# Two-layer adapter and mixture-of-experts kernel: layer one's preparation placed in earlier stages, blocks without a POOL drain, and a combine with another order of loads

**Profiler page.** How to read it: one execution, slowest core, us unless ns; L and a number is a source line. 1 busy time by engine, 2 the same in 40 slices (tenths; PEclk the granted TensorE clock), 3 DMA queues, 4 the chain that set the end, 5 groups by cost and what they waited for, 6 DMA issues and landing times. The chain is left out here.

```text
span 747.0 us, 18335 instructions
## 1 busy us (share of the span) xinstructions
PE 573.4 (77%) x5428; PEld 443.6 (59%) x5429; DVE 401.6 (54%) x1362; ACT 384.9 (52%) x790; POOL 344.9 (46%) x395
## 2 busy tenths in 40 slices
PE   1688989665999346999999999977406999999800
PEld 0233544445999245566666666555306999999800
DVE  6137999951333211345686677655442555665523
ACT  0245876763666002456656565642105888888500
POOL 1264677740000103243576677634542777777700
PEclk9999999966999756999999999965556999999955
DMA  9600011112221570011122212202011222222146
GB/s 286 226 0 1 30 42 36 50 49 68 73 67 57 155 267 15 4 43 42 39 47 58 62 32 61 63 18 51 30 58 44 73 73 73 72 70 72 52 139 198
DMA packets 78360, 54.09 MB, mean 72 GB/s; under 512 B 25833, under 2 KB 71857, under 8 KB 77889
## 3 DMA queue, kind: packets, MB, share of 16 engines
q1 hardware_dynamic: 65728, 35.47, 16.8%
q0 software_dynamic: 6432, 13.25, 5.4%
q10 hardware_dynamic: 6112, 4.29, 1.9%
HBM read 30.36 MB, written 22.62 MB: 71 GB/s over the span
## 5 line engine op out<-in xcount | busy, mean ns | idle before, releaser
L1916 POOL DMA_INDIRECT y_dram<-x_y,x_to x72 | 72.3, 1005 | 38.0 <-DVE x_y L2026 35.9
L1151 POOL DMA_INDIRECT rows_dram<-u_row,u_slots x64 | 63.2, 988 | 55.3 <-DVE u_slots L1788 39.0
L1954 PE MATMUL x_py<-w,x_h 128*128 x576 | 77.0, 277 | 0.1
L1954 PEld LDWEIGHTS x_py<-w,x_h 128*128 128x128 f32 x576 | 70.8, 194 | 0.3 <-issue 0.3
L2015 DVE TENSOR_SCALAR x_h<-x_pc,x_bT 128x128 f32<-128x128 f32 x144 | 44.0, 347 | 49.9 <-PE x_pc L1942 49.7
L1249 PE MATMUL u_py<-u_hh,cwo 128*128 128x512 f32 x128 | 64.1, 595 | 0.0
L1984 ACT ACTIVATE x_held_w<-w 128x512 f32 x72 | 45.4, 630 | 32.1 <-PEq L1042 22.0
L1469 ACT ACTIVATE u_hh<-u_pz 128x512 f32<-128x512 f32 x64 | 36.7, 595 | 36.4 <-PE u_pz L1241 36.1
L1991 ACT ACTIVATE x_h<-x_pa,x_bT 128x128 f32<-128x128 f32 x144 | 45.3, 364 | 13.3 <-PE x_pa L1942 12.9
L1942 PE MATMUL x_pa<-x_xT,x_held_w 128*128 128x128 f32 x288 | 44.9, 279 | 0.0
L1942 PE MATMUL x_pc<-x_xT,x_held_w 128*128 128x128 f32 x288 | 44.8, 279 | 0.0
(11 more groups left out here) (326 smaller groups left out, 1476.1 us busy)
## 6 DMA issues: line engine op xcount, KB each, us to landing
x_xs<-rows_dram SPq DMA_DIRECT2D x72, 65.0 KB
w<-in_mw SPq DMA_DIRECT2D x2, 2048.0 KB, 12.8
f_y<-y_dram SPq DMA_DIRECT2D x16, 256.0 KB, 4.0
cwt<-in_cw SPq DMA_DIRECT2D x1, 2560.0 KB
xs_dram<-zero SPq DMA_DIRECT2D x1, 2304.0 KB, 16.5
e_xs<-xs_dram SPq DMA_DIRECT2D x36, 64.0 KB, 1.8
eo_dram<-e_y SPq DMA_DIRECT2D x36, 64.0 KB, 1.5
x_dram<-x SPq DMA_DIRECT2D x8, 256.0 KB
```

The costliest lines, as they stand in the source:

```text
L1151: pool.indirect_dma_start(rows_dram, bass.IndirectOffsetOnAxis(ap=slots[:, q, k, u:u + 1], axis=0), row[:, q, k, u, :], None).then_inc(sen ...
L1916: pool.indirect_dma_start(y_dram, bass.IndirectOffsetOnAxis(ap=to[t % R][:], axis=0), y[:, t % R, :], None).then_inc(sent[t % R], 16)
L1954: last = nc.tensor.matmul(py[q][:, 0:D], h[:, q, k * P:(k + 1) * P], w2[:, bass.ds(e * FF + k * D, D)], start=(k == 0), stop=(k == KF - 1))
```

**Starting point.**

| what | value |
|---|---|
| median of 3 runs | 746.68 us (744.07 to 749.97) |
| profiled execution | 748.73 us, span 747.0 us |
| mean granted TensorE clock | 0.872 of full |
| PE busy | 573.4 us (77%) |
| DVE, ACT, POOL busy | 401.6, 384.9, 344.9 us |

**Computes.**

```python
x = x + L0_ffn(L0_cond(x, lang))        # layer 0: adapter by language, layer norm, quantised gated FFN
x = x + L1_ffn(L1_cond(x, type))        # layer 1

def L1_cond(x, type_label):             # 5 typed experts, one for each sequence, 2 shared experts
    s0, s1 = dense(x, swi[0], swo[0]), dense(x, swi[1], swo[1])     # dense: relu(x @ wi) @ wo, 128 -> 512 -> 128
    eo = relu(x @ wi[type_label]) @ wo[type_label]
    gate_in = concat([eo[:, 0], s0[:, 0], s1[:, 0]])                # the first token of each sequence
    w = softmax(relu(gate_in @ g1) @ g2)
    return eo * w[:, 0] + s0 * w[:, 1] + s1 * w[:, 2]

def L1_ffn(x):                          # attention of 16 heads in each sequence, then top 2 of 8 experts
    x = x + attention(layernorm(x, ln1) @ w_qkv + b_qkv) @ w_o + b_o
    h = layernorm(x, ln2)
    topv, topi = top_k(h @ gate_w + gate_b, 2)
    moe = sum over the two choices of softmax(topv) * (relu(h @ W1[e] + b1[e]) @ W2[e] + b2[e])
    return x + moe
```

**Change tried.** Layer one's parameters are loaded by SyncE during layer 0; its constants are made on VectorE and GpSimd at the start of the typed experts; the shared experts' part of the gate and the biases' sums are computed at the end of the typed experts; `x1t` is loaded there too. Every block is opened with `no_gpsimd_drain=True`. The ids are p*32 + t instead of t*128 + p, so that `y_dram` is laid out by partition, and the combine issues all its loads at once on two queues, with stores on both. ScalarE runs one small exponential at layer one's start. The core of the diff:

```diff
-        with nc.Block() as block:
+        with nc.Block(no_gpsimd_drain=True) as block:          # in all six stages
...
@@ layer_zero, sync @@
                 sp.dma_start(cwt[:], a["cw"][:, 0:B_SWI, :]).then_inc(wo_loaded, 16)
+                for dst, src in ((prep.wraw[:], a["w_qkv"]), (prep.lng[:], a["ln1_g"]), (prep.lnb[:], a["ln1_b"]),
...
+                                 (b2[:], a["m_b2"].to_broadcast([P, E * D]))):
+                    sp.dma_start(dst, src).then_inc(wo_loaded, 16)
                 for b in range(NB):
                     store(b)
@@ layer_zero, gpsimd, scatter @@
+                    if p == 0:
+                        pool.tensor_copy(prep.x10[:], x1[:, 0, :])
@@ typed_experts, sync, after the first six tile loads @@
+                for i in range(NB):
+                    sp.dma_start(x1t[:, i * SB:(i + 1) * SB, :], x1_dram[i * W:(i + 1) * W, :].rearrange("(u p) d -> p u d", p=P))\
+                        .then_inc(xt_loaded, 16)
                 rolled(sp, step, TT, U, 2)
+                sp.wait_ge(xt_loaded, 16 * NB)
@@ typed_experts, tensor @@
+                def gate_first():
+                    pe.wait_ge(a_made, TT)
+                    pe.wait_ge(c_made, TT)
+                    pe.wait_ge(g_low, 1)
+                    for n, z in enumerate((pa[0], pc[0])):
+                        for k in range(KF):
+                            w, o = n * KF + k, z[:, k * B:(k + 1) * B]
+                            nc.tensor.matmul(o, cws[:, w, 0], xh[:], start=True, stop=False)
+                            nc.tensor.matmul(o, cws[:, w, 0], xl[:], start=False, stop=False)
+                            last = nc.tensor.matmul(o, cws[:, w, 1], xh[:], start=False, stop=True)
+                        last.then_inc(g_z, 1)
+                def gate_second(n):
+                    pe.wait_ge(gh_made, n + 1)
+                    for k in range(KF):
+                        last = nc.tensor.matmul(py[1][:, n * B:(n + 1) * B], cwo[:, n * KF + k], h[:, n, k * B:(k + 1) * B],
+                                                start=(k == 0), stop=(k == KF - 1))
+                    last.then_inc(g_summed, 1)
...
+                nc.tensor.transpose(py[0][:, 0:B], x10[:], ident[:]).then_inc(g_turned, 1)
                 turn(0, 0, 0)
                 turn(0, 1, 1)
+                pe.wait_ge(g_low, 1)
                 rolled(pe, step, TT, U, 1)
+                gate_first()
+                sums_of_biases()
+                gate_second(0)
+                turn_bias()
+                gate_second(1)
@@ typed_experts, vector: constants_made() has 26 small operations @@
+                dve.wait_ge(g_high, 1)
+                nc.vector.tensor_tensor(xl[:], py[0][:, 0:B], xh[:].bitcast(F32), ALU.subtract).then_inc(g_low, 1)
+                constants_made()
                 rolled(dve, step, TT, U, 1)
@@ layer_one, tensor, early(); the rest of it is now in typed_experts @@
                     pe.wait_ge(e0_loaded, 16)
-                    nc.tensor.transpose(pe_[:, 0:B], eo[:, 0, 0, :], ident[:])
...
+                    nc.tensor.transpose(pe_[:, 0:B], eo[:, 0, 0, :], ident[:]).then_inc(g_summed, 1)
                     pe.wait_ge(gT_made, 1)
                     for n in range(3):
                         last = nc.tensor.matmul(pf[:, 0:B], g1[:, n, :], gT[:, n, :], start=(n == 0), stop=(n == 2))
@@ layer_one, scalar @@
+                    act.activation(ge[:], half[:, 0:3], ACT.Exp).then_inc(exp_ready, 1)
@@ the ids @@
-                        last = nc.vector.tensor_scalar(idt[:, k], c[:, C_T:C_T + NT], part[:, 0:1], float(k * T), ALU.add, ALU.add)
+                        nc.vector.tensor_scalar(place[:, k:k + 1], part[:], float(NT), float(k * T), ALU.mult, ALU.add).then_inc(trash_made, 1)
...
+                        nc.vector.tensor_scalar(idt[:, k], c[:, C_T:C_T + NT], 1.0 / P, place[:, k:k + 1], ALU.mult, ALU.add)
@@ combine @@
-        y_view = y_dram[0:2 * T, :].rearrange("(k t p) d -> p k t d", k=2, p=P)
+        y_view = y_dram[0:2 * T, :].rearrange("(k p t) d -> p k t d", k=2, p=P)
...
             def _(sp):
-                for i in range(2):
-                    for k in range(2):
-                        sp.dma_start(y[:, i, k], y_view[:, k, i * SB:(i + 1) * SB, :]).then_inc(loaded[i], 16)
-                with sp.Fori(1, NB // 2) as j:
-                    for q in range(2):
-                        sp.wait_ge(o_made, 2 * j + q - 1)
-                        for k in range(2):
-                            sp.dma_start(y[:, q, k], y_view[:, k, bass.ds((2 * j + q) * SB, SB), :]).then_inc(loaded[q], 16)
+                for i in range(NB):
+                    sp.dma_start(y[:, i, 0], y_view[:, 0, i * SB:(i + 1) * SB, :]).then_inc(loaded[i], 16)
+                for i in range(0, NB, 2):
+                    sp.wait_ge(o_made, i + 1)
+                    sp.dma_start(out_view[:, i * SB:(i + 1) * SB, :], o[:, i]).then_inc(stored, 16)
             def _(act):
+                for i in range(NB):
+                    act.dma_start(y[:, i, 1], y_view[:, 1, i * SB:(i + 1) * SB, :]).then_inc(loaded[i], 16)
+                for i in range(1, NB, 2):
+                    act.wait_ge(o_made, i + 1)
+                    act.dma_start(out_view[:, i * SB:(i + 1) * SB, :], o[:, i]).then_inc(stored, 16)
```

More of the change, by code:

```diff
@@ L1 @@
+from collections import namedtuple
 from contextlib import ExitStack
@@ L52 @@
 HG = H // 4
+GW = D // HG
+NT = T // P
 LO = 32
+Prepared = namedtuple("Prepared", """rowT spread tile_of none half vs x10 wraw wgm lng lnb bcol bqk bkm bvr bv
+                      quad wo bo g1 g2 gT gw gwm gbias gb2 c wide base trash part idt
+                      trib oneb run trashi""")
 def adaln_ffn_moe_kernel(nc, a, out):
@@ L99, in adaln_ffn_moe_kernel @@
         y_dram = nc.dram_tensor("y_dram", (2 * T + XR * P, D), F32, kind="Internal").ap()
+        rowT = sb("p_rowT", [P, NT], I32)
+        spread = sb("p_spread", [P, P])
+        tile_of = sb("p_tile_of", [P, NT])
+        none = sb("p_none", [P, RW])
+        half = sb("p_half", [P, SB])
+        vs = sb("p_vs", [P, SB, BT, HG + 1, GW])
+        x10 = sb("p_x10", [P, D])
+        wraw = sb("p_wraw", [P, 3 * D])
+        wgm = sb("p_wgm", [P, 3 * D])
+        lng = sb("p_lng", [P, 1])
+        lnb = sb("p_lnb", [P, 1])
+        bcol = sb("p_bcol", [P, 2])
+        bqk = sb("p_bqk", [P, 2])
+        bkm = sb("p_bkm", [P, HG])
+        bvr = sb("p_bvr", [P, D])
+        bv = sb("p_bv", [P, D])
+        quad = sb("p_quad", [P, BT])
+        wo = sb("p_wo", [P, D])
+        bo = sb("p_bo", [P, D])
+        g1 = sb("p_g1", [P, 3, D])
+        g2 = sb("p_g2", [P, 3])
+        gT = sb("p_gT", [P, 3, B])
+        gw = sb("p_gw", [P, E])
+        gwm = sb("p_gwm", [P, E])
+        gbias = sb("p_gbias", [P, E])
+        gb2 = sb("p_gb2", [P, E])
+        c = sb("p_c", [P, 2 * E + ET])
+        wide = sb("p_wide", [P, E])
+        base = sb("p_base", [P, E])
+        trash = sb("p_trash", [P, XR])
+        part = sb("p_part", [P, 1])
+        idt = sb("p_idt", [P, 2, NT])
+        trib = sb("p_trib", [P, P], BF16)
+        oneb = sb("p_oneb", [P, P], BF16)
+        run = sb("p_run", [P, E])
+        trashi = sb("p_trashi", [P, XR, TAG], I32)
+        b1, b2, ln2 = sb("b1", [E * KF, P]), sb("b2", [P, E * D]), sb("ln2", [P, 2])
+        prep = Prepared(*(rowT, spread, tile_of, none, half, vs, x10, wraw, wgm, lng, lnb, bcol, bqk, bkm, bvr, bv, quad, wo,
+                  bo, g1, g2, gT, gw, gwm, gbias, gb2, c, wide, base, trash, part, idt, trib, oneb, run, trashi))
         cws = sb("cws", [P, NSH * KF, 2, D], F32R)
@@ L397, in pair_ok @@
             return 0 <= p < NP2
-        with nc.Block() as block:
+        with nc.Block(no_gpsimd_drain=True) as block:
             @block.tensor
@@ L738, in _, with typed_experts @@
                 pool.wait_ge(sent, 16 * S)
-def typed_experts(nc, sb, pb, sem, ident, type_of_tile, xs_dram, eo_dram, w1, w2):
+def typed_experts(nc, sb, pb, sem, ident, ones, tri, hmask, low_part, type_slot, type_of_tile, x1_dram, x1t, xs_dram, eo_dram,
+                  w1, w2, cws, cwo, gbc, prep):
     U, V, R = TILE_UNROLL, 3, 3
     HF = FF // 2
+    C_W, C_O, C_T = 0, E, 2 * E
     with ExitStack() as st:
+        (rowT, spread, tile_of, none, half, vs, x10, wraw, wgm, lng, lnb, bcol, bqk, bkm, bvr, bv, quad, wo, bo, g1,
+         g2, gT, gw, gwm, gbias, gb2, c, wide, base, trash, part, idt, trib, oneb, run, trashi) = prep
+        quarter = sb("e_quarter", [P, BT], stack=st)
+        gslot = sb("e_gslot", [P, NT], stack=st)
+        slotf = sb("e_slotf", [P, 1], stack=st)
+        lnb2 = sb("e_lnb2", [P, 2], stack=st)
+        lnbc = sb("e_lnbc", [P, P], stack=st)
+        perm = sb("e_perm", [P, P], stack=st)
+        bnat = sb("e_bnat", [P, 2], stack=st)
+        offs = sb("e_offs", [P, P], stack=st)
+        place = sb("e_place", [P, 2], stack=st)
+        xh = sb("e_xh", [P, B], F32R, st)
+        xl = sb("e_xl", [P, B], F32R, st)
```

(138 more changed lines are left out.)

182 lines of the change are left out of this document (35 added, 147 removed).

**Effect.** The edit saved 5.5% of the run time.

The changed kernel takes 706.42 us (median of 10 runs, 704.12 to 707.61) against 746.69 us before (10 runs, 744.07 to 752.06). The ratio is 0.945, 95% interval 0.9425 to 0.9475: 40.3 us less. The profiled execution took 706.17 us, span 704.5 us; before it was 748.73 us, span 747.0 us. The median lies inside the predicted 703 to 727 us, near its lower edge.

The account below looks back on a forecast made before the run. Around the change, serial set-up rather than an engine was taken to bound the kernel. Savings of 19 us (preparation, net), 7 (drains) and 7 (combine) sum to 33, so 746.7 - 33 = 714 us, range 703 to 727.

Parts of the forecast that it names:

- its three parts: Savings forecast for the whole kernel: 19 us net from preparing layer one early, 7 from the POOL drains, 7 from the combine.
- layer one's start falls to about 10.5 us, saving 27: At layer one's start, 37.6 us on the path shrink to one gather, a transpose and the part from gT on.
- the gather, put at some 5 us with its transpose: At layer one's start, gather and transpose stay behind and take some 5 us of about 10.5.
- 5 to 6 us for the moved products at the end of the typed stage: The shared experts' gate products, moved into the typed experts, add 5 to 6 us at that stage's end.
- 2 us more in the typed experts: Layer one's DVE constants, moved into the typed experts, delay that stage's first tiles by some 2 us.
- the drains give 3 us at the last border and 4 at the others: Leaving out POOL drains saves 3 us between experts and combine and 4 at the other boundaries together, 7 in sum.
- the combine gains 7 us, because its DMA share rises from 0.67 to 0.9: All loads issued at once with 2 KB runs bring the combine from 32 us to 22 to 24.
- The way to slower that was named: In the experts, y scatters 16 KB apart cost 0.6 us a tile, 43 us lost, about 757 us; slower: chance 0.02.

**Why the prediction was right.**

The direction and the total were right, 714 us forecast and 706.4 measured, and each of its three parts was there. Their sizes were off: the forecast had 19 us for the preparation, 7 for the drains and 7 for the combine, and the profiles show 16.4, 13.7 and 10.3. That the total came within 8 us is in part luck, as the first error goes the other way than the two others.

**What made the kernel faster.** Three separate things, which by the profiles add up to 40.4 us. Layer one's preparation moved under earlier work: its start fell from 37.8 to 13.8 us, and net of what the move costs elsewhere that is 16.4 us. With the preparation put back alone the kernel took 723.8 us instead of 706.4. The POOL drains at the stage borders: 13.7 us net; with the drains put back alone the kernel took 721.2 us. The combine, with all loads queued at once in longer runs: 10.3 us, from 30.4 to 20.1; with its old loop put back alone the combine took 30.9 us and the kernel 716.2. No one of them is the whole: without the early preparation the kernel is still 21 us faster than the 744.9 us of the kernel before on that chip.

**Step: layer one's start falls to about 10.5 us, saving 27.** It fell to 13.8 us, saving 24.05. The term that was mis-sized is the gather, put at some 5 us with its transpose: from its issue to the transpose's start it took 6.8 us, because the two 2 MB weight loads, which came 14 us after the gather before the change, are now issued just ahead of it. With those loads held until the gather had landed it took 2.67 us, and the start was 4.1 us shorter.

**Step: 5 to 6 us for the moved products at the end of the typed stage.** From the last typed tile to layer one's first load the time grew by 7.1 us. The products were sized well: they end 6.2 us after the last tile (246.22 to 252.40), and in part hide that tile's store, which was waited for before. What the prediction didn't see is a drain: this border ends with a barrier that clears the semaphores and drains POOL in every version, so that layer 0's 32 scatters, no longer drained at their own border, are paid here. With all other drains back the way shrank by 2.9 us, and in the kernel with the late preparation but no drains at the blocks' ends it grew by 2.65.

**Step: 2 us more in the typed experts.** 3.1 us. All of it arises in the first twelve of the 36 tiles. The first result left VectorE 8.3 us after the stage's first load instead of 7.4. The fourth came 1.5 us later still: SyncE now issues the eight loads of `x1t` first, so that the seventh tile's rows are asked for 8.9 us after the stage's first load instead of 2.8, and TensorE, which turns that tile before it ends the fourth, waits for them (0.5 us by the trace, which names no cause for the rest). The last 0.7 us, up to the twelfth tile, were not traced to a cause.

**Step: the drains give 3 us at the last border and 4 at the others.** They gave 5.9, and 2.7 + 7.7 at the others less the 2.6 us of the put-off drain: 13.7 us where 7 were forecast. This is the step that was furthest off. The prediction set the 8.7 us before the combine against 3.2 us at a border where POOL is idle, a difference of 5.5 us, and yet counted 3, without a reason; its own rows gave nearly the 5.9 that were measured. What is left without the drain, the last scatter's landing and the barrier, takes 2.7 us. And its rows show one border only: the longest, 10.75 us between layer one and the experts, where POOL had issued most DMAs (97), was not among them.

**Step: the combine gains 7 us, because its DMA share rises from 0.67 to 0.9.** It gained 10.3 us. The share did rise, to 0.93. But the forecast kept the engines' work as it was, and it fell too, from 0.71 x 30.4 = 21.6 us to 0.93 x 20.1 = 18.7, as the loads now have 2 KB runs. With the old layout and all loads at once the work was 1.03 x 22.9 = 23.6 us and the combine took 22.9 us: 7.5 us for the loads at once, 2.8 us for the layout. So the work is no fixed amount either: with the same 512-byte runs it was 21.6 us in the loop and 23.6 with all loads queued.

**The way to slower that was named,** a stretched experts' stage for scatters to rows 16 KB apart, didn't come: 144.46 us before, 144.32 after.

**Layer 0's 2 us.** In the two profiles layer 0 ended 1.95 us earlier after the change. Nothing shows it to be the change's: in six kernels with the changed layer 0 its last scatter started between 165.8 and 170.5 us, and in the two with the layer 0 of before at 169.3 and 170.2.

**What to carry to other kernels.**

- Divide both spans at the same marks, above all at the borders between stages. The two longest pipelines, 264 and 144 us, hadn't moved by 0.2 us; the gain lay in the borders, a serial start and the tail.
- A drain after POOL has issued DMAs costs more the more it has issued, and leaving it out once only moves the bill if a later barrier drains too. Ask which barrier comes next.
- When loads move forward, look at what is issued in their place: a small transfer that a chain waits for should go ahead of megabytes that nobody needs yet.

**What the runs showed of the hardware.**

- A drain of POOL at a block's end took 2.7 us after 32 indirect DMAs, 5.9 after 72 and 7.7 after 97, each time as the difference of the same border with and without it: 0.08 us for each DMA, though the code waits for all of them to land before the block ends. After 169 it took 8.6 us, so the growth ends somewhere; where is open.
- A gather of 64 KB took 6.8 us from its issue to the first use beside 4 MB of loads on another queue, and 2.7 us alone.
- Runs of 2 KB instead of 512 bytes in a 4 MB load with a 2 MB store beside it cut the time by 2.8 us with all loads queued at once, and by nothing in a loop that leaves the engines idle.
- Layer 0's end wanders by 4.7 us between kernels whose code for that stage is the same. The granted clock fell at different times in it: in 150 to 160 us its mean was 0.83 of full in the changed kernel (part of the stretch at 2.4 GHz, part at 1.2), 0.50 with the drains back (1.2 GHz throughout) and 1.00 with the combine's loop back (2.4 GHz throughout). Over 140 to 160 us the three kernels with a mean of 0.90 or more ended layer 0 at 165.8 to 168.1 us, the five with 0.75 or less at 168.9 to 170.5. The two go together; which brings the other was not tested.
